# A graph and expert layer on one core: five turns of result loads in the final norm, seven experts' weights on chip

### What does this kernel compute?

```python
xn = layernorm(x)                                   # x: 6250 x 256, f32
x = x + gnn(xn, edge_attr, W, A, src, dst) + mix(xn, ...)   # 100000 edges
x = x + ffn(layernorm(x), ...)

def ffn(x, gate_w, gate_b, w1, b1, w2, b2, gamma, beta):    # 16 experts, top 2, hidden 512
    topk_vals, topk_idx = top_k(x @ gate_w + gate_b, 2)
    topk_w = softmax(topk_vals)
    h = relu(einsum("bsh,ehf->bsef", x, w1) + b1)
    expert_out = einsum("bsef,efh->bseh", h, w2) + b2
    moe = sum over the two chosen experts of topk_w * expert_out
    y = x + moe
    return (y - mean(y)) / sqrt(var(y) + 1e-5) * gamma + beta
```

### What does the change do?

The expert weights and biases get a scope of their own, which closes before `final_norm`; the final norm's buffer for results grows from 2 turns to 5 (`RB`) and may lie in that space. SyncE issues the loads of all turns first, in order, with a wait for `y_done` from turn 5 on, and the stores after them. `WR`, the number of experts whose weights are held at once, goes from 4 to 7; the node update then loads seven experts, and ScalarE nine in the expert stage instead of twelve.

```diff
-WR = 4
+WR = 7
...
-        s.w1_sb = sb("w1_sb", [P, WR, DC, FF], F32)
-        s.w2_sb = sb("w2_sb", [P, WR, FC, D], F32)
-        s.b1_sb = sb("b1_sb", [P, NX, FC], F32)
-        s.b2_sb = sb("b2_sb", [P, NX, D], F32)
-        s.beta_sb = sb("beta_sb", [P, D], F32)
+        expert_ctx = ctx.enter_context(ExitStack())
+        xb = lambda name, shape, dt: expert_ctx.enter_context(nc.sbuf_tensor(name, shape, dt))
+        s.b1_sb = xb("b1_sb", [P, NX, FC], F32)
+        s.b2_sb = xb("b2_sb", [P, NX, D], F32)
+        s.beta_sb = xb("beta_sb", [P, D], F32)
+        s.w1_sb = xb("w1_sb", [P, WR, DC, FF], F32)
+        s.w2_sb = xb("w2_sb", [P, WR, FC, D], F32)
...
         experts(s)
+        expert_ctx.close()
         final_norm(s)
...
-        DB = 8
-        res = sb("f_res", [P, 2, 2, G, D], F32)
+        DB, RB = 8, 5
+        res = sb("f_res", [P, RB, 2, G, D], F32)
...
             fetch(sp, 0, 0)
-            fetch(sp, 1, 0)
-            fetch(sp, 1, 1)
+            for i in range(1, TURNS):
+                if i >= RB:
+                    sp.wait_ge(y_done, (i - RB + 1) * G)
+                for j in range(2):
+                    fetch(sp, i, j)
             for i in range(TURNS):
                 sp.wait_ge(o_ready, (i + 1) * G)
                 sp.dma_start(turn_of(s.out, i), s.h_keep[:, i * G:(i + 1) * G, 0:D]).then_inc(out_out, 16)
-                if i + 2 < TURNS:
-                    sp.wait_ge(y_done, (i + 1) * G)
-                    for j in range(2):
-                        fetch(sp, i + 2, j)
```

More of the change, by code:

```diff
@@ L1663, in final_norm @@
         in_bank = lambda q: min(q | 1, G - 1) + 1
-        res_in = [[sem(f"f_res_in{b}{j}") for j in range(2)] for b in range(2)]
+        res_in = [[sem(f"f_res_in{i}{j}") for j in range(2)] for i in range(RB)]
         gamma_in, eps_set, by_ready, y_done, mv_ready, std_ready, scaled, o_ready, out_out, link_sem = map(
@@ L1670, in fetch @@
         def fetch(engine, i, j):
-            engine.dma_start(res[:, i % 2, j, :, :], turn_of(s.results[j * NP:(j + 1) * NP, :], i)).then_inc(res_in[i % 2][j], 16)
+            engine.dma_start(res[:, i % RB, j, :, :], turn_of(s.results[j * NP:(j + 1) * NP, :], i)).then_inc(res_in[i % RB][j], 16)
         @block.sync
@@ L1714, in _ @@
                     pe.wait_ge(by_ready, 2 * k + j + 1)
-                    pe.wait_ge(res_in[i % 2][j], 16 * (i // 2) + 16)
-                    last = pe.matmul(y_of(k), by[:, k % DB, j, :], res[:, i % 2, j, q, :], start=False, stop=(j == 1))
+                    pe.wait_ge(res_in[i % RB][j], 16 * (i // RB) + 16)
+                    last = pe.matmul(y_of(k), by[:, k % DB, j, :], res[:, i % RB, j, q, :], start=False, stop=(j == 1))
                 last.then_inc(y_done, 1)
```

### What does the profiler show before the change?

One profiled execution on the slowest core, in us unless ns is written; L12 is line 12 of the kernel. 1 busy time (PEld: TensorE's weight loads), 2 busy tenths in 40 slices (PEclk: granted clock), 3 DMA queues, 4 the chain that ended last, 5 costly groups with the idle time before them and its releaser, 6 DMA issues. The chain is left out here.

```text
span 2361.1 us, 43454 instructions
## 1 busy us (share of the span) xinstructions
PE 1702.0 (72%) x12645; PEld 1474.2 (62%) x12645; DVE 1096.4 (46%) x3353; ACT 691.0 (29%) x1303; POOL 1181.8 (50%) x1247
## 2 busy tenths in 40 slices
PE   5956666028787877788788877678299989896543
PEld 5956565026666666666666665577199988785432
DVE  7969999853333333333333333466222222222334
ACT  1319998001111111111111111233044434333210
POOL 2426777037777777777777777146522222221000
PEclk9998998556767677766766667788599999998766
DMA  7947665013333333333333333348422222522233
GB/s 260 330 145 241 225 230 168 1 50 111 111 111 112 112 111 111 111 110 111 112 112 111 111 111 111 112 138 232 133 81 71 82 79 85 161 81 94 87 110 97
DMA packets 187190, 299.38 MB, mean 127 GB/s; under 512 B 40480, under 2 KB 119580, under 8 KB 186977
## 3 DMA queue, kind: packets, MB, share of 16 engines
q1 hardware_dynamic: 121324, 147.72, 20.1%
q0 software_dynamic: 47552, 129.93, 18.4%
q10 hardware_dynamic: 18260, 21.16, 2.7%
HBM read 255.36 MB, written 44.14 MB: 127 GB/s over the span
## 5 line engine op out<-in xcount | busy, mean ns | idle before, releaser
L1022 POOL DMA_INDIRECT g_rows<-xn_rows,srcT x784 | 743.1, 948 | 328.0 <-issue 316.4
L1130 PE MATMUL g_pA<-g_place,g_rows 128*128 128x128 f32 x3136 | 738.9, 390 | 210.0 <-DMA g_rows<-xn_rows,srcT 127.3
L1130 PEld LDWEIGHTS g_pA<-g_place,g_rows 128*128 128x128 f32 x3136 | 589.8, 270 | 358.5 <-issue 252.1
L1083 DVE TENSOR_TENSOR agg<-agg,g_pA 128x256 f32 x196 | 82.5, 421 | 580.9 <-PE g_pA L1130 580.5
L1569 POOL DMA_INDIRECT results<-x_res,x_place x108 | 104.9, 971 | 354.2 <-DVE x_res L1632 354.2
L1554 ACT ACTIVATE x_hid<-x_pH,b_sb 128x128 f32<-128x128 f32 x432 | 158.0, 367 | 253.4 <-PE x_pH L1593 228.8
L1599 PE MATMUL x_pY<-w_sb,x_hid 128*128 128x256 f32 x864 | 215.2, 393 | 15.9 <-DVE x_res L1632 15.9
L1010 ACT ACTIVATE g_sq<-g_dev 128x256 f32<-128x256 f32 x49 | 20.4, 416 | 694.3 <-DVE g_dev L1041 694.3
L1593 PEld LDWEIGHTS x_pH<-x_xT,w_sb 128*128 128x128 f32 x1728 | 213.6, 196 | 14.7 <-issue 8.7
L1593 PE MATMUL x_pH<-x_xT,w_sb 128*128 128x128 f32 x1728 | 216.3, 280 | 3.9 <-issue 2.5
L1077 DVE TENSOR_SCALAR g_place<-g_ramp,relT,alphaT 128x128 f32<-128x128 f32 x784 | 206.6, 361 | 24.8 <-issue 23.9
(11 more groups left out here) (284 smaller groups left out, 1984.0 us busy)
## 6 DMA issues: line engine op xcount, KB each, us to landing
t_low<-low_digits SPq DMA_DIRECT2D x98, 512.0 KB, 4.5
a_attr<-in_edge_attr SPq DMA_DIRECT2D x49, 512.0 KB, 5.4
x_rows<-rows_by_expert SPq DMA_DIRECT2D x109, 129.0 KB
g_rows<-xn_rows,srcT POOLq DMA_INDIRECT x784, 2.8
w_sb<-in_w ACTq DMA_DIRECT2D x24, 512.0 KB, 5.0
f_res<-results SPq DMA_DIRECT2D x13, 896.0 KB, 9.3
xt<-in_x SPq DMA_DIRECT2D x49, 128.0 KB, 3.5
xn_rows<-xn ACTq DMA_DIRECT2D x7, 896.0 KB
```

Source lines behind the costliest of these rows:

```text
L1022: pool.indirect_dma_start(rows[:, t % GU, :], None, s.xn, bass.IndirectOffsetOnAxis(ap=s.srcT[:, t:t + 1], axis=0)).then_inc(row_in[t % GU ...
L1130: last = pe.matmul(pA[n][:, c, :], rows[:, q, c * P:(c + 1) * P], place[:, q, :], start=(m == 0 and c == 0), stop=(m == WT_TILES - 1 and c ...
```

### How fast was the old version?

| | us |
|---|---|
| median of three runs | 2360.09 (2358.91 to 2365.99) |
| profiled execution, its own time | 2362.9 |
| its span | 2361.1 |
| node update, from the first to the last scatter | 1547.5 to 1696.0 |
| experts, from the first to the last matmul | 1711.9 to 2163.7 |
| final norm, from its first load to the end | 2176.1 to 2361.1 |
| busy over the span: PE, DVE, ACT, POOL | 1702.0, 1096.4, 691.0, 1181.8 |

### What happened to the run time?

The edit saved 3.6% of the run time.

| | before | after |
|---|---|---|
| median, us | 2362.29 (2358.91 to 2365.99) | 2277.01 (2274.41 to 2281.44) |
| ratio to before | 1 | 0.9641, 95% interval 0.9618 to 0.9663 |
| span of the profiled execution | 2361.1 | 2275.4 |
| first hidden matmul of the experts | 1711.9 | 1711.0 |
| experts, from there to the last x_res | 452.8 | 443.1 |

The change makes the kernel 85 us shorter, 3.6%. In the two profiled executions (spans 2361.1 and 2275.4) the final norm gives 75.2 us of the 85.7, the experts 9.7, and all that comes ahead of them 0.9. Executions of the kernel before lie up to 7 us apart (2358.91 to 2365.99), so a few us between two single profiles say little.

The account below looks back on a forecast made before the run. The prediction took the last stage to be set by a wait for loads, issued only behind each turn's last result. From 2360.1 us it subtracted 81 for the norm and 1 for refills, giving 2278 us, range 2268 to 2294.

Parts of the forecast that it names:

- The mechanism: Final norm: next loads issue only behind a turn's last result; removing that wait takes five periods from 138.3 to 57.5, 81 us less.
- five turns of space: Final norm: turns 2 to 4 load from the start, 5 and 6 are released by y_done long before they are needed.
- 11.5 us: Final norm, period left over PSUM's two halves: freeing a bank 0.8, seven tiles 9.1, statistics 1.3, handovers 0.3.
- 57.5 us: Final norm: five periods of 11.5 us after the change, instead of 138.3 us.
- three refills fewer: Expert stage: three refills fewer on ScalarE may give 1 us.
- counted as nothing: End of node update: three more experts' weights, 3.1 MB, about 11 us at 294 GB/s, where DMA share falls to 0.23; no cost.
- The way to no gain that was named: Longer weight queue delays b_in, tail rows and experts; final stage bound by mixed transfers. Chances: same 0.01, slower 0.02.
- The 294 GB/s: Final norm: rate a load reached alone; at it turns 1 to 6, 11.0 MB, land within some 45 us, ahead of use.
- 131 us of transfers: Final norm, no-gain case: 19.3 MB of mixed reads and stores at half of 294 GB/s would take 131 us.
- 2320: Kernel time in us left by the transfer-bound norm; another 40 us lost at the experts' start would end it at 2362.
- the sum of 2278 us: Whole kernel: 2360.1 less 81 for the norm and 1 for the refills; range 2268 to 2294 us.

### Why was the prediction right, and where its sizes were off?

**The main cause: a load stood behind a store.** Before, SyncE issued the loads of turn i+2 only after the store of turn i, which waited for VectorE's last result of that turn. VectorE normalises turn i only after the statistics of turn i+1, so by then TensorE had nothing left to do. Every one of five periods ran in series through the load (9.3 to 9.6 us), seven tiles (9.8 to 10.7 us), the statistics (1.3 us), VectorE's normalising (5.6 us) and the issue of the store and the loads (1 us): 138.3 us in five periods of 27.7. After the change the load is on the path once, and the five periods take 63.15 us. With the change to the norm alone, four experts' weights held as before, the final norm went from 185.0 to 109.3 us, and the kernel took 2284.0 us beside 2365.0 of before. These 81 us are more than the norm's 75.7. In the profiled executions the expert stage is 4.9 us shorter too (447.9 us beside 452.8), though that edit changes nothing in it but the place of its buffers; why stays open. The mechanism was forecast, with 81 us for it; in the two profiled executions the final norm gave 75.2.

**The name that the forecast gave it was half right.** It spoke of five turns of space, with which turns 2 to 4 are under way from the start. Space is one of two sufficient ways: with two turns of space but the loads issued ahead of the stores the kernel took 2277.0 us, and with five turns and the old order 2276.7, both as much as with the two together (2277.0). With two turns of space, a load released by the last matmul of turn i has the whole of turn i+1's matmuls to run beside.

**The period that was left.** The forecast was 11.5 us, set by the two halves of PSUM: a freed bank, seven tiles at 1.30 us, the statistics. Two of the five periods are 11.62. The other three are 13.3, since TensorE's granted clock fell from 1.00 to 0.50, its lower level of 1.2 GHz, for a few us. TensorE had stood idle for 2.3 us ahead of each turn. The forecast priced all tiles at the full clock; its 57.5 us were too small by 5.6, of which 5.1 are the clock and 0.6 the 0.1 us by which each period is longer. With matmuls put into those waits all five periods were 11.6 us, 58.1 together. The Trainium skill says in "TensorE: Matmul & The Clock Gate", section "What's actually happening", that the throttled state is the default and that activity releases it; the run with busy waits agrees (clock 1.00 through all five periods, where it had been 0.50 in part of three).

**The weights.** The forecast gave 1 us to three refills fewer, the price of their issue on ScalarE. They are worth about 7 us: with four experts held instead of seven the changed kernel took 7.3 us more, and with the weights as the only change the kernel took 5.9 to 10.6 us less than before. The step that was missing is contention: a refill of 1 MB is in the DMA engines together with the 128 KB scatter of results that the next turn waits for, and with the load of its rows. In the same turn of the same expert the wait was 3.46 us without a refill and 7.71 us with one. With the refills cut to 2 KB, all issues kept, the expert stage fell from 443.1 to 420.5 us, 2.5 us for each of nine refills. The Trainium skill states the ground for it in "DMA: Bandwidth & Descriptors", section "Issuing engines are not separate DMA queues": transfers of ScalarE, SyncE and GpSimd run on the same 16 engines and interleave. The trace agrees so far as a scatter issued by GpSimd was held up by loads that ScalarE issued; in which order their packets went no run here shows.

**What was rightly counted as nothing.** Three more experts at the end of the node update, 3.1 MB, raised the DMA share in a little used stretch from 0.23 to 0.86; the first hidden matmul of the experts came at 1711.0 us, before at 1711.9. The way to no gain that was named, a late start of the experts and a norm bound by transfers, did not come: loads and stores stayed off the path.

**Two readings that were off and did no harm.** The 294 GB/s, taken for loads alone, is the rate of a pair of loads and of the store issued just ahead of them (2211.8 us): between 2211 and 2224 us 2.8 MB went through, three transfers of 896 KB. The loads queued in the changed kernel ran at 349 GB/s. And 131 us of transfers in place of a norm of 185 would end at 2306 us, not at the 2320 that was named, unless some 14 us of start and tail are added, which the forecast doesn't say.

**Luck in the total.** In the profiled executions the forecast had 5.6 us too much for the norm and 8.7 too little for the experts, misses of opposite sign. It forecast 82 us less than 2360.1; measured were 85 less than 2362.3, the median with one more execution of the kernel before. So the sum of 2278 us came closer to the measured 2277.0 than its parts deserve.

### What carries over to other kernels?

In a queue of transfers that one engine issues in order, ask of every load what stands ahead of it: a store that waits for the last stage of a pipeline also holds back the load for its first stage. Moving the load ahead of the store cost no memory here and brought as much as space for five turns. A prefetch that nobody waits for is still paid by the transfers that somebody waits for; hold more on chip, or put it where the DMA engines are idle, and price it by the longest wait beside it rather than by its issue.

### What did the runs show of the hardware?

- TensorE stood idle for 2.3 us ahead of each of five turns of the norm, with 9 to 11 us of work between, and its granted clock fell to 0.50 in three of them. Five matmuls of no use in each wait kept it at 1.00 and made the five periods 5.1 us shorter (63.15 to 58.1 us).
- The loads of results, queued several deep, ran at 349 GB/s (2197 to 2200 us). In the kernel before, two loads and a store issued together ran at 294 GB/s (2213 to 2222 us), their start included.
- Four stores of 896 KB issued one right after another in the norm, beside the last loads, added nothing to its length (109.2 us against 109.8).
- With 1 MB of weights in the DMA engines beside it, a 128 KB scatter kept VectorE idle for 7.71 us, against 3.46 us in the same turn without them.
